# Padding blocks of a convolution input zeroed once, and the order of ScalarE and VectorE changed at both ends

### What does this kernel compute?

```python
n, c, h, w = x.shape                      # 8, 128, 64, 64; g = 4
t1 = p1_w * x
t2 = x + t1
t4 = relu(x)
t5 = unfold(x, 3, 7, padding=(1, 3))      # n, c, 21, h, w
t7 = einsum('oc,nchw->nohw', p7_w, t4)
t9 = x[:, :, None] - unfold(t7, 1, 5, dilation=(1, 3), padding=(0, 6))
t10 = grouped product of t2 with p10_w    # c*21 rows
t11 = einsum('nck,nmk->ncm', t1, t5) / sqrt(h * w)
t13 = einsum('ncm,nmk->nck', t11, t10) / sqrt(c * 21)
return maximum(t13, t9.mean(2))
```

### What was edited?

The host array x_conv holds 17 of the 19 blocks; xw shrinks with it, and the VectorE operations that fill v_planes write the inner 17 blocks. GpSimd zeroes the two outer blocks of all of v_planes once. On ScalarE, relu and t2 stand elsewhere at the start, in the steady loop and at the end; on VectorE, box sums are moved at the start and in the last image; some banks of the last image change. TensorE's and SyncE's programs keep their order.

```diff
+BLOCKS_IN = 17
-        xw = sb("xw", [P, 3, 2, 2, BLOCKS_PAD, PAIRS + 1])
+        xw = sb("xw", [P, 3, 2, 2, BLOCKS_IN, PAIRS + 1])
-        tail_p7 = {3: ps_y[2][0], 4: ps_y[2][1], 6: ps_t13, 7: ps_y[0][1]}
-        tail_t13 = [ps_y[0][0], ps_y[1][1], ps_y[2][0], ps_y[2][1], ps_p7, ps_y[1][0], ps_t13, ps_y[0][1]]
+        tail_p7 = {1: ps_y[2][0], 3: ps_y[2][1], 4: ps_y[0][1], 5: ps_y[2][0], 6: ps_t13}
+        tail_t13 = [ps_y[0][0], ps_y[1][1], ps_y[2][1], ps_y[0][1], ps_y[2][0], ps_y[1][0], ps_t13, ps_p7]
+        def inner(b, planes):
+            return v_planes[:, b, planes, 1:1 + BLOCKS_IN, :]
# GpSimd, first; TensorE waits for it ahead of unit 0
+            nc.gpsimd.memset(v_planes[:, :, :, 0:BLOCKS_PAD:BLOCKS_PAD - 1, :], 0.0).then_inc(edges_zeroed, 1)
# ScalarE, start
             copy_two(2)
+            t2_half(0, 0)
+
+            copy_two(3)
             relu(0, 1)
-            t2_half(0, 0)
-
-            copy_two(3)
             t2_half(0, 1)
             base_half(0, 0)
             seed_x(0, 2)
             base_half(0, 1)
-            relu(0, 2)
 
             copy_two(4)
             seed_x(0, 3)
+            relu(0, 2)
             t2_half(0, 2)
...
# ScalarE, steady loop (late = n == 2)
                 copy_two(u - 1)
-                relu(n - 1, 2)
-                t2_half(n - 1, 0)
+                if n == 2:
+                    relu(n - 1, 2)
+                t2_half(n - 1, 2 - 2 * late)
                 base_half(n - 1, 1)
                 seed_x(n - 1, 2)
-                t2_half(n - 1, 1)
+                t2_half(n - 1, 3 - 2 * late)
...
                 copy_two(u + 2)
-                t2_half(n - 1, 6)
+                t2_half(n, 0)
                 base_half(n - 1, 7)
                 seed_x(n, 0)
-                t2_half(n - 1, 7)
+                relu(n, 2)
+                t2_half(n, 1)
                 base_half(n, 0)
                 seed_x(n, 1)
# ScalarE, end
             copy_two(UNITS - 1)
+            seed_x(LAST, 2)
+            t2_half(LAST, 2)
             base_half(LAST, 1)
-            seed_x(LAST, 2)
             seed_x(LAST, 3)
             seed_x(LAST, 4)
-            relu(LAST, 2)
-            t2_half(LAST, 0)
-            base_half(LAST, 2)
             seed_x(LAST, 5)
             relu(LAST, 3)
+            base_half(LAST, 2)
             seed_x(LAST, 6)
             seed_x(LAST, 7)
-            t2_half(LAST, 1)
+            t2_half(LAST, 3)
             base_half(LAST, 3)
-            for h in range(2, 4):
-                t2_half(LAST, h)
+            t2_half(LAST, 4)
             base_half(LAST, 4)
             base_half(LAST, 5)
+            for h in range(5, 8):
+                t2_half(LAST, h)
             scale_a(LAST)
-            for h in range(4, 6):
-                t2_half(LAST, h)
             base_half(LAST, 6)
             base_half(LAST, 7)
-            for h in range(6, 8):
-                t2_half(LAST, h)
# VectorE: the planes, four places like this one
-                nc.vector.tensor_tensor(v_planes[:, b, V_1], second_rows(b, BACK)[0], first_rows(b, BACK)[1],
+                nc.vector.tensor_tensor(inner(b, V_1), second_rows(b, BACK)[0], first_rows(b, BACK)[1],
# VectorE, start
             seeds(4)
+            box_sums(0, 1)
             planes_low(6)
             planes_high(6)
-            box_sums(0, 1)
# VectorE, steady loop, last image
                 planes_high(u + 4)
+                if n == LAST:
+                    box_last(LAST, 1)
+                    box_pairs(LAST, 2)
+                    box_fours(LAST, 2)
                 max_half(n - 1, 4)
             seeds(UNITS - 1)
             max_half(LAST - 1, 5)
-            box_last(LAST, 1)
             turn_y(UNITS - 2)
-            box_pairs(LAST, 2)
-            box_fours(LAST, 2)
+            box_last(LAST, 2)
             max_half(LAST - 1, 6)
-            box_last(LAST, 2)
# host
+    rows = rows[..., 1:1 + BLOCKS_IN, :]
```

More of the change, by code:

```diff
@@ L115, in conv_seq_kernel @@
         zeroed = sem("zeroed")
+        edges_zeroed = sem("edges_zeroed")
         p1_plus_ready = sem("p1_plus_ready")
@@ L294, in seed_x @@
                         wait(act, base_ready, h - 1)
-                elif n < LAST or h < 3:
+                elif n < LAST or h == 0:
                     act.wait_ge(base_ready, i)
-                elif h < 5:
+                elif h in (1, 3):
                     act.wait_ge(y_turned, 2 * (UNITS - 2))
+                elif h == 2:
+                    act.wait_ge(base_ready, 8 * n + 1)
+                elif h == 4:
+                    act.wait_ge(y_turned, 2 * (UNITS - 1))
                 elif h == 5:
-                    act.wait_ge(base_ready, 8 * n + 3)
+                    act.wait_ge(base_ready, 8 * n + 2)
                 elif h == 6:
@@ L303, in seed_x @@
                 else:
-                    act.wait_ge(y_turned, 2 * (UNITS - 1))
+                    act.wait_ge(base_ready, 8 * n + 3)
                 copy(p7_bank(n, h)[:], xn[:, h // 2, (h % 2) * HALF:(h % 2 + 1) * HALF]).then_inc(x_seeded, 1)
@@ L340, in _ @@
             copy_two(2)
-            relu(0, 1)
             t2_half(0, 0)
             copy_two(3)
+            relu(0, 1)
             t2_half(0, 1)
@@ L381, in _ @@
                 u = GROUPS * n
+                late = n == 2
                 copy_two(u - 1)
-                relu(n - 1, 2)
-                t2_half(n - 1, 0)
+                if n == 2:
+                    relu(n - 1, 2)
+                t2_half(n - 1, 2 - 2 * late)
                 base_half(n - 1, 1)
                 seed_x(n - 1, 2)
-                t2_half(n - 1, 1)
+                t2_half(n - 1, 3 - 2 * late)
                 base_half(n - 1, 2)
@@ L392, in _ @@
                 relu(n - 1, 3)
-                t2_half(n - 1, 2)
+                t2_half(n - 1, 4 - 2 * late)
                 base_half(n - 1, 3)
                 seed_x(n - 1, 4)
-                t2_half(n - 1, 3)
+                t2_half(n - 1, 5 - 2 * late)
+                if late:
+                    t2_half(n - 1, 4)
                 scale_a(n - 1)
                 relu(n, 0)
+                if late:
+                    t2_half(n - 1, 5)
                 base_half(n - 1, 4)
@@ L403, in _ @@
                 relu(n, 1)
-                t2_half(n - 1, 4)
+                t2_half(n - 1, 6)
                 base_half(n - 1, 5)
                 seed_x(n - 1, 6)
-                t2_half(n - 1, 5)
+                t2_half(n - 1, 7)
                 base_half(n - 1, 6)
@@ L468, in early_planes @@
                 if u == 0:
-                    nc.vector.tensor_tensor(v_planes[:, u, V_2], x1, x2, ALU.subtract).then_inc(early_ready, 1)
+                    nc.vector.tensor_tensor(inner(u, V_2), x1, x2, ALU.subtract).then_inc(early_ready, 1)
                 else:
@@ L476, in early_difference @@
                 x1, x3 = second_rows(u, BACK)
-                nc.vector.tensor_tensor(v_planes[:, u, V_3], x3, x1, ALU.subtract).then_inc(v_ready, steps)
+                nc.vector.tensor_tensor(inner(u, V_3), x3, x1, ALU.subtract).then_inc(v_ready, steps)
             def low(u, ready):
                 b = u % 3
-                second = first_rows(b, FRONT)[1].unsqueeze(1).broadcast_to([P, 2, BLOCKS_PAD, PAIRS])
-                nc.vector.tensor_tensor(v_planes[:, b, V_0:V_2 + 1], xw[:, b, FRONT, :, :, 0:PAIRS], second,
+                second = first_rows(b, FRONT)[1].unsqueeze(1).broadcast_to([P, 2, BLOCKS_IN, PAIRS])
+                nc.vector.tensor_tensor(inner(b, slice(V_0, V_2 + 1)), xw[:, b, FRONT, :, :, 0:PAIRS], second,
                                         ALU.subtract).then_inc(ready, 1)
@@ L506, in planes_high @@
                 x1, x3 = second_rows(b, BACK)
-                nc.vector.tensor_tensor(v_planes[:, b, V_3], x3, x1, ALU.subtract).then_inc(v_ready, 1)
+                nc.vector.tensor_tensor(inner(b, V_3), x3, x1, ALU.subtract).then_inc(v_ready, 1)
             def seeds(u):
@@ L583, in _ @@
             x0, x2 = first_rows(0, FRONT)
-            nc.vector.tensor_tensor(v_planes[:, 0, V_0], x0, x2, ALU.subtract).then_inc(v_ready, 1)
+            nc.vector.tensor_tensor(inner(0, V_0), x0, x2, ALU.subtract).then_inc(v_ready, 1)
             early_difference(0, 2)
@@ L751, in one_two @@
                 if k == 0:
+                    if u == 0:
+                        pe.wait_ge(edges_zeroed, 1)
                     if u < 2:
@@ L997 @@
             x_conv[:, g, order] = rows[:, g, [phase - 1 for phase in PHASES_OF[g % 2, order]]]
-    x_conv = x_conv.reshape(N_IMG, GROUPS, 2, P, 2, BLOCKS_PAD, PAIRS + 1)
+    x_conv = x_conv.reshape(N_IMG, GROUPS, 2, P, 2, BLOCKS_IN, PAIRS + 1)
     p1_rows = p1.reshape(C, PAIRS, 2).transpose(1, 2, 0)
```

### What does the profiler show before the change?

The page is one execution under the profiler, slowest core; times in us unless marked ns, Lnnn a source line. Parts: engine busy times, 40 slices in busy tenths (PEclk is TensorE's granted clock), DMA queues, the critical chain, the costliest instruction groups (busy, mean ns, idle before and its releaser), DMA issues.

```text
span 408.5 us, 10377 instructions
## 1 busy us (share of the span) xinstructions
PE 392.9 (96%) x4104; PEld 171.7 (42%) x4104; DVE 337.6 (83%) x395; ACT 249.1 (61%) x714; POOL 84.7 (21%) x71
## 2 busy tenths in 40 slices
PE   7997989999999999999999999999999999999895
PEld 2221563433733364333733356333833337332551
DVE  5987987999998897979979798879979799857822
ACT  1035529676376773767566771767656773766971
POOL 0442000622022221222022220222222220222300
PEclk9999999999999999999999999999999999999997
DMA  8999506976657939479477758479385774344114
GB/s 319 406 412 408 222 1 231 399 253 216 194 218 257 329 141 363 128 271 353 132 281 249 260 207 293 137 277 361 131 337 175 253 289 153 133 132 129 53 50 157
DMA packets 28705, 95.09 MB, mean 233 GB/s; under 512 B 3312, under 2 KB 3568, under 8 KB 28656
## 3 DMA queue, kind: packets, MB, share of 16 engines
q1 hardware_dynamic: 28656, 94.42, 63.4%
HBM read 77.63 MB, written 16.78 MB: 231 GB/s over the span
## 4 chain that ended last, share of the span: by engine, by line
PE 81%; DMA 6%; DVE 5%; ACT 4%; issue 2%; SPq 1%; DVEq 0%; ACTq 0%
PE ps_y L715 35%; PE ps_p L737 13%; PE ps_y L798 13%; PE ps_t L737 12%; PE ps_y L726 7%; DMA xn<-x_nat 4%; DMA xw<-x_conv 2%; ACT t L324 2%; DVE box L555 1%; PE ps_y L737 1%; ACT base L266 1%; DVE ps_y L515 1%; DVE pair_sum L538 1%; DVE box L546 1%; SPq L164 0%
## 5 line engine op out<-in xcount | busy, mean ns | idle before, releaser
L715 PE MATMUL ps_y<-v_planes,u_planes 64*64 64x512 f32 x1536 | 193.7, 596 | 3.5 <-DVE ps_y L518 1.8
L236 POOL TENSOR_TENSOR t1T<-t1T,p1T_sb 128x512 f32<-128x512 f32 x60 | 77.5, 1315 | 280.6 <-PE ps_y L726 245.4
L324 ACT ACTIVATE t<-xn,p_plus 128x64 f32<-128x64 f32 x512 | 128.0, 335 | 0.0
L737 PE MATMUL ps_p<-box,p_fifth 64*64 64x512 f32 x464 | 119.5, 591 | 2.1 <-DVE box L555 1.7
L737 PE MATMUL ps_t<-t,aT 64*64 64x512 f32 x448 | 116.0, 593 | 1.0 <-ACT t L324 0.9
L715 PEld LDWEIGHTS ps_y<-v_planes,u_planes 64*64 64x64 f32 x1536 | 57.0, 132 | 117.7 <-issue 95.1
L266 ACT ACTIVATE base<-ps_p 128x512 f32<-128x512 f32 x58 | 34.6, 597 | 82.3 <-PE ps_p L737 81.8
L798 PEld LDWEIGHTS ps_y<-t1T,yT 128*128 128x128 f32 x512 | 57.8, 192 | 6.5 <-issue 5.7
L569 DVE TENSOR_TENSOR base<-ps_t,base 128x512 f32<-128x512 f32 x56 | 38.5, 687 | 26.4 <-PE ps_t L737 26.4
L798 PE MATMUL ps_y<-t1T,yT 128*128 128x128 f32 x512 | 59.3, 277 | 0.0
L528 DVE STREAM_TRANSPOSE yT<-ps_y 128x512 f32<-128x512 f32 x64 | 42.0, 694 | 15.2 <-PE ps_y L726 15.2
(11 more groups left out here) (42 smaller groups left out, 151.3 us busy)
## 6 DMA issues: line engine op xcount, KB each, us to landing
xw<-x_conv SPq DMA_DIRECT2D x64, 627.0 KB, 7.9
xn<-x_nat SPq DMA_DIRECT2D x32, 512.0 KB, 4.5
t1T<-x_pix SPq DMA_DIRECT2D x32, 512.0 KB, 7.4
out<-base SPq DMA_DIRECT2D x64, 256.0 KB, 5.9
u_planes<-w_tiles SPq DMA_DIRECT2D x4, 672.0 KB, 9.1
p1T_sb<-p1T SPq DMA_DIRECT2D x1, 128.0 KB, 12.0
p_sb<-p7T SPq DMA_DIRECT2D x1, 64.0 KB, 12.1
p_sb<-p SPq DMA_DIRECT2D x1, 32.0 KB, 12.3
```

Source lines behind the costliest of these rows:

```text
L236: nc.gpsimd.tensor_tensor(part, part, p1T_sb[:, e, :].unsqueeze(1).broadcast_to([P, 4, C]), ALU.mult).then_inc(t1_ready, 1)
L324: last = nc.scalar.activation(t2[:, h, W * r:W * (r + 1)], xn[:, f, at:at + W], ACT.Copy, scale=p1_plus[:, 8 * h + r:8 * h + r + 1])
L715: last = nc.tensor.matmul(dst[TILE * pair:TILE * pair + TILE, :], weights_of(rows_of(half), u, weights, TILE * k, TILE), data_of(rows_of(h ...
L737: last = nc.tensor.matmul(dst[cols, 0:data.shape[-1]], weights[rows, cols], data[rows, :], start=start, stop=False, skip_group_check=True)
```

### How fast was the old version?

| what | value |
|---|---|
| time, median of 3 runs | 411.43 us (408.55 to 411.97) |
| profiled execution, its own time | 410.26 us |
| its span | 408.5 us |
| TensorE matmul busy | 392.9 us, 96% |
| VectorE busy | 337.6 us, 83% |
| ScalarE busy | 249.1 us, 61% |
| GpSimd busy | 84.7 us, 21% |
| mean granted TensorE clock | 0.994 |
| DMA moved | 95.09 MB |
| chain that ended last | TensorE 81%, DMA 6%, VectorE 5%, ScalarE 4% |

### What happened to the run time?

The edit saved 2.6% of the run time.

| kernel | median | runs |
|---|---|---|
| before | 411.70 us | 4, 408.55 to 413.68 |
| after | 400.20 us | 4, 400.09 to 400.37 |

The ratio of after to before is 0.974, with a 95% interval of 0.970 to 0.979: the change makes the kernel 2.1 to 3.0% faster. The spans of the two profiled executions are 408.5 and 398.4 us.

A forecast was written before the change was run, and what follows sets the result against it. The prediction took TensorE to bound the kernel, with time to win only at the two ends. Terms of 0.4 + 1.6 + 2.3 + 2.7 = 7.0 us, less about 0.5 us, took 411.4 to 405.0 us, range 401.0 to 409.5.

The forecast's parts named there:

- The middle keeps its time: Middle of the kernel: TensorE is busy throughout and every matmul stays, so shorter subtractions and smaller loads save nothing there.
- Start, smaller loads ahead of the first matmuls: Start: each of 14 loads shrinks by 68 KB, 2.3 us of transfer together; 0.4 us counted before the first matmul.
- Start, the copy ahead of relu: Start: copy_two(3) goes ahead of relu(0, 1) on ScalarE, taking 1.6 us of TensorE's 1.8 us wait on the seeds.
- Box waits: Near 56, 374 and 380 us: early box sums and earlier relu(LAST, 2) take most of TensorE's box waits, 2.3 us.
- End: After the last product with t1: t2 made ahead of scale_a lets 88 matmuls go back to back, gaining 2.7 us.
- The 0.5 us that waits would give back: No place named: waits that reappear behind another engine give back about 0.5 us of the gain.
- The strongest rival: Steady slots: base or seed copies held behind t2, 0.7 us in each of 24, gives 421 us; slower-by-over-1% chance 0.05.

### Why was the prediction right in direction and too small?

The forecast was 405.0 us with a range of 401.0 to 409.5 and a 0.71 chance of faster by over 1%. Measured: 400.2 us, so it was faster, by 11.5 us where 6.4 were forecast, and the time lies 0.8 us below the range. The mechanisms it named were the right ones. Three of its four terms were too small, most of all the one for the end; and its starting point, the median of the kernel before, held time lost to the clock that no term took from it.

**Main cause.** The gain comes from the new orders of ScalarE and VectorE at both ends of the kernel. With the orders alone (19 blocks loaded as before) the kernel took 400.94 us, with the padding alone 408.07, with both 400.20, against 410.35 to 411.7 us before. On its own the padding is worth 2.3 us, on top of the orders 0.7 us, as it shortens the same wait on the seeds (1.8 to 0.7 us) that the new order removes. TensorE is busy in all of the middle, and its lead grows by only 0.37 us in 312 us of it. Its last matmul ends 10.4 us earlier in the profiled executions (393.99 against 404.43 us): 3.7 us are won by 56 us, 0.4 us in the middle, 2.4 us by box sums made earlier in the last image, and 4.0 us after the last product with t1, where ScalarE no longer makes t2 while TensorE waits.

**The middle keeps its time: right.** VectorE's operations on v_planes fell from 1430 to 1299 ns and from 800 to 735 ns, about 0.26 us a unit. Nearly nothing of it is seen in the middle: the lead there grows by 0.38 us with the padding alone and by 0.09 us with the orders alone. For these sizes the Trainium skill ("VectorE: DVE Perf Modes", section "The TRN2 errata") has a formula for a float32 tensor_tensor, (N + 151) / 0.96 ns, by which estimates for 1216, 1088, 608 and 544 elements are 1424, 1291, 791 and 724 ns; the trace agrees within 11 ns.

**Start, smaller loads ahead of the first matmuls: 0.4 us forecast**, 0.65 us in this pair of traces, but 0.3 us on average over all kernels profiled, whose spread is 0.6 us; the forecast is not contradicted. It held that 2.3 us of transfer fall away and counted only the part before the first matmul. It left out that the second x also lands earlier (33.60 in place of 35.20 us), so that the padding on its own removes most of the seeds' wait, too. This changes how the terms add, not the sum: the orders of the start, put back alone, cost 1.9 us, though the two waits that they remove in the kernel before come to 2.8 us.

**Start, the copy ahead of relu: 1.6 us forecast, 1.95 us measured** (the lead goes from 0.65 to 2.60 us, and by the same 1.95 us with the orders alone). The whole wait of 1.8 us went.

**Box waits: 2.3 us forecast, 3.5 us measured** (1.1 us at 56 us, 2.4 us in the last image). TensorE waited four times on the box in the kernel before, 3.3 us in all; the forecast named three places (56, 374 and 380 us) and took 2.3 us. These three, 2.8 us, all went; the other 0.7 us of the lead lies in the matmuls around them, which take less time where no wait breaks them up. The fourth, 0.47 us at 93 us, is in the middle and stayed. With the box sums of the last image alone put back the kernel took 402.56 us, 2.4 us more.

**End: 2.7 us forecast, 4.0 us measured**, the largest miss. The forecast set the matmuls' end in the kernel before at 403.2 us, where VectorE starts the first of its last four maxima; the last matmul ended at 404.43 us, and these 1.2 us are the miss. The new end was met by luck. The forecast let 88 matmuls go at 0.108 us each from the box products behind the last product with t1 on, 9.7 us in all, and the trace has 9.64 us; but only 80 matmuls stand there (8 of the 88 in the window from 390 to 409 us belong to the product with t1), 8.6 us at that pace. The 8 too many made up for a wait of 0.48 us on aT and for the ends of the stretch. Of the 4.0 us, 2.3 us are TensorE's waits for the late t2, and 1.7 us the lower clock behind them in the profiled execution of before: with t2 alone put back behind scale_a the same stretch took 11.91 us at full clock, against 13.61 us before and 9.64 us after. That kernel took 404.52 us, 4.3 us more than the kernel after, but 1.6 us of it lay in a last store that took 4.4 us behind the last maximum in place of 2.75 us, and no run explains it.

**The 0.5 us that waits would give back: right.** scale_a now stands behind all of t2. ScalarE is still in the last 24 of its activations when the product with t1 is done, and starts the copy to aT 1.06 us after TensorE has started the box products (385.41 against 384.35 us), where it was 0.10 us before (390.92 against 390.82). TensorE waits 0.48 us for it. With t2 put back behind scale_a the copy started at 384.73 us and this wait was not there. Whether scale_a one half of t2 earlier would keep both gains was not run.

**What no term held: the clock in the other runs of before.** The forecast saw that the last matmuls of its trace went at half the rate. But it subtracted from the median, 411.4 us, what it read in one execution of 410.26 us. That execution lost 1.7 us to the clock (its last 20 matmuls took 4.49 us, against 2.79 us with the same waits at full clock); without them it would have taken 408.6 us, as its fastest runs did. Among 13 runs of the kernel before, the three fastest (408.57 to 408.95 us) had mean clocks of 0.997 to 1.000, the three slowest (411.97 to 412.40 us) 0.990 and 0.991. The kernel after has 400.09 to 400.37 us at 0.997 to 1.000. So by an estimate from these runs 8.4 us of the gain are waits (408.6 to 400.2 us), and the 2 to 3 us by which the medians of before lie above 408.6 us are the lower clock. Where it fell in the runs without a trace is not shown.

**The strongest rival**, steady slots slowed by seeds and bases behind t2 (421 us), did not show: the lead grew a little in the middle.

Open: why the run with t2 put back ends with a slow last store, and why its clock stayed full in its last matmuls where that of the kernel before fell after waits of the same length. Matmuls put into those waits as fillers did not settle it: they ended the stretch 1.5 us later, and the clock had been full without them. The changed banks and the earlier seeds on ScalarE in the last image were not run apart from the rest.

### What carries over to other kernels?

Where one engine is busy in all of the middle, look at the ends alone, and time the same instruction in both traces: a table of leads says at once which stage won what. An in-order engine that stands before a DMA wait also holds the small copy queued behind it on which the bottleneck depends; put such copies first, and move work whose inputs are early (t2 needs x alone) ahead of the point where the bottleneck has nothing left to hide it, but not in front of the small copy for which the bottleneck waits next (aT here, 0.48 us). When two parts of a change remove the same wait, undoing each alone shows less than its rows promise, so run each part alone as well.

### What did the runs show of the hardware?

The clock of TensorE fell within the last 10 us of the kernel before: after two windows with 1.09 and 1.14 us busy of 2, the granted clock was 0.61 and then 0.54, so that it ran at 1.2 GHz in most of them, and made 12 matmuls in 2 us where from 392 to 394 us at 1.00 (2.4 GHz) it had made 24. The Trainium skill ("TensorE: Matmul & The Clock Gate", section "What's actually happening") tells of the same two levels, set by how busy the array was recently; that agrees. Yet in the run with t2 put back two windows with 1.06 and 1.17 us busy were followed by 20 matmuls in 2 us at 1.00. The same waits cost or did not cost the clock. The 13 runs of the kernel before spread by 3.8 us, the 10 with the padding alone, which keep all waits at the end, by 4.0 us, and the four of the kernel after by 0.3 us. But the four runs with t2 put back spread by 0.7 us only, so the waits on t2 alone do not bring the spread of before; what does is open.
